# Spreading the groups of down products over the steps of a tile's first round

### What does this kernel compute?

```python
xn = _layernorm(x, axis=-1)
s = _L0_attn_ref(xn, ...)      # projections, then a recurrence over 2048 tokens:
    sab = einsum('bhvk,bhk->bhv', S, kk_)
    S = S * exp(w_) + sab * b_ + v_ * k_
    y = einsum('bhvk,bhk->bhv', S, r_)
g = _silu(_L0_ffn_ref(xn, ...))  # 8 heads, the top 10 of 64*64 experts each:
    h = einsum('bsd,bshkd->bshk', x, w_down)
    h = gelu(h, approximate=False) * scores
    out = einsum('bshk,bshkd->bsd', h, w_up)
x = x + s * g
```

### What does the change do?

The table of steps is changed; no product is added or left out, and the order of groups stays. Groups 0 to 7 stood in steps 8, 9, 9, 10, 10, 12, 12, 13, and now stand in 3, 4, 8, 9, 10, 11, 12, 13.

```diff
 EXPERTS_AT = {"one_hots": (-1, 5, 8, 10, 16, 18, 21, 23), "weights": (1, 6, 15, 16, 17, 19, 22, 24),
               "weigh": (14, 15, 16, 17, 18, 20, 23, 25),
-              "down": (8, 8, 9, 9, 9, 9, 10, 10, 10, 10, 12, 12, 12, 12, 13, 13)}
+              "down": (3, 3, 4, 4, 8, 8, 9, 9, 10, 10, 11, 11, 12, 12, 13, 13)}
```

### What does the profiler show before the change?

How to read it: one execution, slowest core, us unless ns; L and a number is a source line. 1 busy time by engine, 2 the same in 40 slices (tenths; PEclk the granted TensorE clock), 3 DMA queues, 4 the chain that set the end, 5 groups by cost and what they waited for, 6 DMA issues and landing times.

```text
span 1373.5 us, 23471 instructions; the slowest of 8 cores (1349.2 to 1373.5 us)
## 1 busy us (share of the span) xinstructions
PE 1144.7 (83%) x8198; PEld 939.0 (68%) x8198; DVE 1136.6 (83%) x3578; ACT 330.1 (24%) x853; POOL 913.0 (66%) x1164
## 2 busy tenths in 40 slices
PE   2666869788878998899979988799979988887987
PEld 2444648676767777687767777687767776766875
DVE  3288789899998998889978998889988998885425
ACT  0421312313050314222230404231231305101013
POOL 0267887778776877678767877678776877774000
PEclk9565969999997999879987999879996999779987
DMA  9201010101010101001010101001010101000161
GB/s 300 91 14 35 16 51 5 34 19 41 22 37 19 41 22 30 26 3 48 14 36 19 41 23 33 23 8 51 12 31 19 38 15 37 11 7 5 40 222 35
DMA packets 81430, 53.96 MB, mean 39 GB/s; under 512 B 53408, under 2 KB 78112, under 8 KB 80288
## 3 DMA queue, kind: packets, MB, share of 16 engines
q1 hardware_dynamic: 81312, 52.47, 13.2%
HBM read 41.97 MB, written 10.49 MB: 38 GB/s over the span
## 4 chain that ended last, share of the span: by engine, by line
DVE 40%; PE 39%; issue 8%; POOL 6%; ACT 5%; DMA 1%; SPq 1%; DVEq 0%; POOLq 0%; ACTq 0%
PE ps_h L1557 11%; PE ps_a L1557 9%; PE ps_u L1557 8%; PE ps_f L1557 8%; DVE t_kk L1516 5%; DVE ring L1533 5%; DVE ps_u L1522 4%; POOL zr L711 2%; DVE scores L1182 2%; PE ps_s L1557 2%; ACT gh L922 2%; DVE scores L1127 1%; POOL t_dvk L736 1%; DVE sel L1191 1%; DVE gh L1277 1%
## 5 line engine op out<-in xcount | busy, mean ns | idle before, releaser
L736 POOL TENSOR_TENSOR t_dvk<-ring,decay 128x384 f32<-128x384 f32 x256 | 228.8, 894 | 228.8 <-DVE ring L1533 228.8
L1557 PE MATMUL ps_u<-t_kk,cst 128*128 128x384 f32 x512 | 263.4, 601 | 129.6 <-DVE t_kk L1516 128.7
L1557 PEld LDWEIGHTS ps_f<-zr,cst 128*128 128x128 f32 x2048 | 274.8, 213 | 20.8 <-issue 8.0
L1557 PE MATMUL ps_f<-zr,cst 128*128 128x96 f32 x2048 | 277.3, 297 | 0.0
L711 POOL TENSOR_TENSOR zr<-ring,r_t 128x256 f32<-128x256 f32 x256 | 215.0, 855 | 0.0
L1557 PEld LDWEIGHTS ps_u<-t_kk,cst 128*128 128x128 f32 x512 | 89.4, 215 | 172.0 <-DVE t_kk L1516 167.7
L1522 DVE TENSOR_TENSOR ps_u<-ps_u,behind 128x384 f32<-128x384 f32 x256 | 142.1, 555 | 76.2 <-PE ps_u L1557 75.2
L1557 PE MATMUL ps_h<-xh,wdown 128*128 128x128 f32 x1024 | 153.4, 312 | 33.0 <-ACT gh L922 32.7
L742 POOL TENSOR_TENSOR t_dvk<-t_dvk,vk 128x128 f32<-128x128 f32 x256 | 162.8, 636 | 24.2
L1557 PEld LDWEIGHTS ps_h<-xh,wdown 128*128 128x128 f32 x1024 | 142.2, 221 | 50.9 <-ACT gh L922 47.3
L1557 PE MATMUL ps_h<-wup,gh 128*128 128x256 f32 x512 | 138.8, 423 | 6.7 <-DVE gh L1277 6.7
(11 more groups left out here) (264 smaller groups left out, 1676.5 us busy)
## 6 DMA issues: line engine op xcount, KB each, us to landing
vk<-v_scratch SPq DMA_DIRECT2D x128, 128.0 KB
x_in<-in_x SPq DMA_DIRECT2D x16, 256.0 KB, 2.8
wdown<-in_down SPq DMA_DIRECT2D x1, 4096.0 KB, 25.4
wup<-in_up SPq DMA_DIRECT2D x1, 4096.0 KB, 36.7
zr<-kept SPq DMA_DIRECT2D x3, 1024.0 KB, 7.4
cst<-in_params SPq DMA_DIRECT2D x1, 2651.5 KB, 12.0
kept_v<-xxx SPq DMA_DIRECT2D x16, 128.0 KB, 1.9
kept<-yr SPq DMA_DIRECT2D x32, 64.0 KB, 2.0
```

Source lines behind the costliest of these rows:

```text
L736: gp.tensor_tensor(v(t_dvk, 0, *STATE), state_after(j - 1), of_step(decay[turn.par], j), ALU.mult).then_inc(s_pd, 1)
L1557: return te.matmul(o, lhs, rhs, start=first, stop=last)
```

### How fast was the old version?

| what | before |
|---|---|
| median of 3 runs | 1380.7 us (1378.52 to 1391.13) |
| the profiled execution | 1375.27 us, span 1373.5 us (core 6, the slowest) |
| spans of the 8 cores | 1349.2 to 1373.5 us |
| mean granted TensorE clock, core 6 | 0.858 |
| busy share: PE, DVE, POOL, ACT | 83%, 83%, 66%, 24% |
| chain that ended last: DVE, PE, issue | 40%, 39%, 8% |
| PE down products (ps_h<-xh,wdown) | 153.4 us busy, 33.0 us idle before them, for ACT gh |
| one Gelu (128x512) | 0.60 us |
| one table load of ACT (it comes before a function of another table) | 1.28 us |

### Faster or slower?

New time over old: 0.967, so faster.

The changed kernel takes 1337.1 us (median of 4 runs, 1335.7 to 1338.8) against 1385.9 us for the kernel before, beside it. The ratio is 0.967, with a 95% interval of 0.962 to 0.973.

The account below looks back on a forecast made before the run. TensorE, working its queue in order, was taken to bound the scan steps. 10.5 us given back less 4.1 us added is 6.4 us a tile, 45 us in seven tiles, less some 5 us for waits: 1341 us, range 1325 to 1366.

Parts of the forecast that it names:

- Steps 9, 10 and 12 were to give back 10.5 us: Second down groups taken out of these steps end their hold on the next ps_u: 4.2, 2.0 and 4.3 us a tile.
- Table loads were to fall where ScalarE is idle: Added ScalarE table loads, from Gelu standing between Tanh steps, fall in its idle time; no cost was counted for them.
- the rival: Early groups at the lower clock, 3.8 us each; four more table loads delay projections: 1396 us; slower by over 1%: 0.04.
- The early groups were to cost 3.8 us: Groups put in steps 3 and 4, which have no room on TensorE, add 2.0 and 1.8 us at full clock.
- Step 11 was to cost almost nothing, 0.3 us at most: A group of 2.05 us fits TensorE's 2.95 us idle there; at most 0.3 us for the Gelu behind it.
- The 5 us taken off for such waits: Some 5 us off the whole gain for waits surfacing on VectorE and GpSimd once the steps are short.
- Filling the gap was to keep the clock from falling in step 12: A group in step 11's 2.95 us TensorE gap may hold the clock; counted within step 12's 4.3 us.

### Why was the prediction right, and where its terms were wrong?

The prediction was 1341 us, range 1325 to 1366; measured were 1337.1 us, 3.3% faster. Direction and size held. The mechanism of the sum held too; several of its terms did not, and their errors partly cancelled. That the time came within 4 us is in part luck: the sum had 40 us to gain (45 less 5), the mean span of the eight cores fell by 31, and the slowest core, which the time is taken from, by 36.5.

**The main cause.** A second group of down products in a step stood in TensorE's queue ahead of ps_u, the product that the recurrence waits for. Where the granted clock was 1.00 throughout, steps 9, 10 and 12 took 7.32, 5.84 and 5.38 us with two groups (kernel before) and 5.53, 4.04 and 3.81 us with one (changed kernel): 1.79 + 1.80 + 1.57 = 5.16 us a tile. The mean over seven tiles and eight cores fell by 7.14 us in the three steps (8.22 to 6.21, 5.93 to 3.95, 6.95 to 3.80); the other 2.0 us are groups that no longer ran at the lower clock. Given back were 1.42 us in steps 3 to 5, 1.21 in steps 11 and 13 and 0.38 in steps 0 and 1; the second round of the tile (steps 16 to 31) gained 0.47. Net 4.66 us a tile, 33 us in seven tiles, and the mean of the cores' spans fell by 31. What was given back (3.0 us) leaves some 2 us a tile of the shorter queue's 5.16, about as much as the fuller clock brought. With the group of step 11 put back as the second in step 12, the kernel was at 0.977 of the time before instead of 0.967, and step 12 at 7.50 instead of 3.80 us. For step 12 the share of the queue is shown with the clock the same: with a group's products only repeated in step 11, the pair in step 12 took 5.38 us at a granted clock of 1.00 in all 56 tiles (seven tiles on eight cores), and the single group of the changed kernel took 3.80 us, also at 1.00 in all 56. For steps 9 and 10 it is a reading of step lengths at one clock.

**Steps 9, 10 and 12 were to give back 10.5 us.** They gave 7.1. Step 10 was right (2.0 forecast and measured). Steps 9 and 12 were mis-sized (4.2 and 4.3 forecast, 2.0 and 3.15 measured), because they were read from a tile in which they took 9.80 and 8.23 us. Over all tiles and cores the means were 8.22 and 6.95: step 9 ran partly at the lower clock in 22 of 56 tiles, step 12 in 39. Step 9 also got a wait that is 0.94 us longer and that nobody had counted, the next point.

**Table loads were to fall where ScalarE is idle.** Wrong. Two loads a tile were added, not the four of the rival: the page of the changed kernel counts 867 ScalarE instructions against 853, which is 14 for seven tiles, since the Tanh of steps 5 and 6 ran without a load after a Gelu. One of the two, before the Exp of step 6, lies in a chain that ends in the Gelu of step 8, and TensorE waits 2.83 us for that instead of 1.89. With only these loads added to the kernel before it took 0.5% longer (1387.0 against 1380.1 us). In the traces a load takes 1283 ns and nothing else stands beside it: the copy ahead of the added load ended at 522.08 us, the load began at 522.10, and the Exp at 523.39. The Trainium skill, "ScalarE: Activation LUTs" (section "What ACT_TABLE_LOAD costs"), gives 1283 ns for a load and a drain of 1380 ns besides. The trace agrees with the 1283 ns and shows no drain.

**The early groups were to cost 3.8 us.** They cost 1.42 us over steps 3 to 5, for two reasons. The prediction saw no room in step 3, which was busy 4.16 of 4.16 us; but that window had a granted clock of 0.59. With the group added step 3 took 4.3 us in 22 of 56 tiles, at a granted clock of 1.00, against a mean of 4.00 before, so that the group cost 0.3 us there; elsewhere, with the clock low for a part, it took 5.9 us or more. And step 5 fell by 0.9 us: its end had waited 0.69 us for VectorE's t_kk in the tile of before (core 6), and in the changed kernel (core 4) it waits for nothing. That VectorE had more of its work done by then is a reading; no run tests it.

**Step 11 was to cost almost nothing, 0.3 us at most.** It and step 13 grew by 0.6 us each, but not because of the group. With a group's products repeated in step 11 and nothing moved, the step stayed at 3.85 us; with the group taken out of step 11 of the changed kernel, it stayed at 4.54. VectorE has the same work in steps 9 to 13 (22 us busy) in 22.8 us instead of 28.7, mean over all tiles and cores, and in all 56 tiles the next ps_u of steps 11, 12 and 13 waits for it. The 5 us taken off for such waits were close: 1.21 us a tile is 8 us.

**Filling the gap was to keep the clock from falling in step 12.** Right. With nothing moved and a group's products only repeated in the gap, step 12 took 5.38 us at a granted clock of 1.00 in every tile. Before, TensorE was idle for 2.94 to 3.02 us ahead of it in all 56 tiles, and the step took 5.4 us in 17 of them and 6.6 to 9.5 in 39, so the length of the gap alone does not decide it. The Trainium skill, "TensorE: Matmul & The Clock Gate" (section "What's actually happening"), says that "the default state is throttled, and activity releases the throttle". The trace agrees in this step. But that kernel took as long as before (ratio 0.998), since the lower clock then came more often in steps 18 to 20, 1.6 us more. The clock's time in one step is not a gain until the tile is added up.

**What the prediction did not see** is that one move brings as much as the whole change. With one group moved from step 10 to 11, no early groups and the pairs in 9 and 12 kept, the kernel took 1332.2 us, ratio 0.961. It gains 1.8 us a tile in steps 10 and 11, and the rest in time at the lower clock: 0.8 in step 9, 1.6 in step 12, 2.4 in steps 18 to 20. With a further group moved, from step 9 to step 3 in effect, it was some 25 us slower (ratio 0.981): the pair in 9 undone brought 0.9 us, step 3 cost 2.1, steps 18 to 20 2.8. So undoing the other two pairs by way of steps 3 and 4 brought no gain that the two intervals (0.954 to 0.968, 0.962 to 0.973) can tell.

**What stays open** is what sets the moment at which the clock falls near step 17. That this moment decides step 18 the traces do show. Between the run with one group moved and the run with repeated products, the lengths of steps 13 to 16 agree to 0.01 us and that of step 17 to 0.03, and in both TensorE's idle times in steps 14 to 17 were at most 1.7 us before the fall. With one group moved the clock fell 0.6 to 1.4 us after the start of step 17 in 48 tiles and was back within step 18, which took 5.6 to 6.0 us. With repeated products it fell 0.5 us before to 0.1 us after that start in 24 tiles and 2.3 to 2.9 us after it in 22, and came back only in step 20; step 18 took 7.4 us in these 46. (The other 8 of the first run are the seventh tile, where step 18 takes 5.1 us in every kernel.) So the 2.4 us that the one move gained in steps 18 to 20 hang on about 1 us of timing, and another kernel cannot count on them.

### What carries over to other kernels?

Where an in-order engine serves a recurrence, put at most so much side work into a step as its idle time holds, and fill idle steps first, with work that has to be done anyway: one such move did as much here as the whole change, and repeated products in the same gap gained nothing. Read a term from all tiles and cores rather than from one that shows it well, and look for the next engine's busy time over the same stretch: the stretch cannot get shorter than that. An early placement of a Gelu also moves ScalarE's table loads, which have to be followed to the chain that they land in.

### What was not expected of the hardware?

- Moving one group of products by one step changed the granted clock seven steps later: steps 18 to 20 took 13.8 us instead of 16.2, and the mean granted clock rose from 0.874 to 0.903.
- Work that nobody reads, 16 matmuls in an idle gap, left its own step at 3.85 us and the kernel at 0.998 of its time.
- In steps 16 and 17 the clock fell to its lower level though TensorE had not been idle for more than 1.7 us at a stretch since step 14.
- The cores run the same program on data of the same shape, and their spans in the kernel before lie 24 us apart, with granted clocks of 0.858 to 0.895; the shortest spans have the highest clock.
